# Splitting the experts' weights eight, six and four steps ahead of the end of the image pipeline instead of four, two and none

### What does this kernel compute?

```python
def _L0_ffn_ref(x, Wg, W1, b1, W2, b2):
    scores = softmax(mean(x, axis=1) @ Wg.T, axis=-1)       # per image
    sel = top_k(scores, 1)                                  # one of E = 3 experts
    h = gelu(einsum('bth,ehf->betf', x, W1) + b1, approximate=False)
    y = einsum('betf,efh->beth', h, W2) + b2
    return einsum('beth,be->bth', y, scores * one_hot(sel, E))

h = tokens(x)                                               # patches, layer norm, linear
h = h + attention(_layernorm(h))
h = h + _L0_ffn_ref(_layernorm(h), ...)
```

### Which lines change?

The calls that split expert e move from steps 60 + 2e to steps 56 + 2e, and to other places in the step. On ScalarE `expert_high` leaves the end of `norm_h1` for the end of `square_x`. On VectorE `expert_low` leaves the end of `residual` for the end of `stats_tokens`. On GpSimd `expert_stack` leaves the end of `root_h1`, where it ran in steps 61 + 2e, for the end of `sum_squares`. On SyncE the loads of experts 1 and 2 leave the end of `save_h1` in steps 60 and 62 for a place ahead of the stores in steps 57 and 59.

```diff
--- before.py
+++ after.py
@@ -381,9 +381,6 @@
                 wait(sp, h1_ready, im.upto(d))
                 sp.dma_start(h1_dram[n].rearrange("o p f -> (o p) f"),
                              h1[s].rearrange("p a b -> p (a b)")).then_inc(h1_saved[s], 16)
-                for e in (1, 2):
-                    if im.stands_at(B - 7 + 2 * e - d):
-                        load_expert(e)
 
             @of_image
             def save_y2(im, d):
@@ -426,6 +423,9 @@
                     load_weights()
                 if im.stands_at(0):
                     begin_experts()
+                for e in (1, 2):
+                    if im.stands_at(B - 9 + 2 * e):
+                        load_expert(e)
                 save_y2(im, -2)
                 save_h1(im, -1)
 
@@ -572,9 +572,6 @@
                 pool.tensor_tensor(rstd2, sh2, minus_half, ALU.pow).then_inc(ln2_rooted, 1)
                 wait(pool, ln2_rooted, im.upto(d))
                 pool.tensor_tensor(shift2, minus_mean2, rstd2, ALU.mult).then_inc(ln2_stat[2], 1)
-                for e in range(E):
-                    if im.stands_at(B - 5 + 2 * e - d):
-                        expert_stack(e)
 
             @of_image
             def sum_squares(im, d):
@@ -586,6 +583,9 @@
                 pool.tensor_tensor(xsq[:, 0], xsq[:, 0], xsq[:, 1], ALU.add).then_inc(xsq_fold[1], 1)
                 wait(pool, xsq_fold[1], im.upto(d))
                 pool.tensor_tensor(xsq_sum, xsq[:, 0], xsq[:, 2], ALU.add).then_inc(xsq_summed, 1)
+                for e in range(E):
+                    if im.stands_at(B - 5 + 2 * e - d):
+                        expert_stack(e)
 
             def step(im):
                 root_tokens(im, 1)
@@ -614,6 +614,9 @@
 
                 wait(act, xsq_summed, im.upto(d - 1))
                 act.activation(xsq, xcat[im.slot(d, 4)], ACT.Square).then_inc(xsq_ready, 1)
+                for e in range(E):
+                    if im.stands_at(B - 5 + 2 * e - d):
+                        expert_high(e)
 
             def high(psum, dst, scale, ready, prev_used, done, im, d):
 
@@ -703,9 +706,6 @@
                     last = act.activation(y2[:, j], h1[s][:, j], ACT.Identity, bias=shift2[:, j:j + 1],
                                           scale=rstd2[:, j:j + 1])
                 last.then_inc(y2_ready, 1)
-                for e in range(E):
-                    if im.stands_at(B - 6 + 2 * e - d):
-                        expert_high(e)
 
             @of_image
             def high_y2(im, d):
@@ -906,6 +906,9 @@
             @of_image
             def stats_tokens(im, d):
                 norm_stats(h0[im.slot(d, 4)], h0_ready, bn1, mv1, ln1_stat, im, d)
+                for e in range(E):
+                    if im.stands_at(B - 6 + 2 * e - d):
+                        expert_low(e)
 
             def low(psum, dst, scale, high_done, split, im, d):
                 wait(dve, high_done, im.upto(d))
@@ -1002,9 +1005,6 @@
                 dve.scalar_tensor_tensor(h1[s].rearrange("p a b -> p (a b)"), W[0:T, 0:2 * D], 1.0 / (S_ACT * S_W),
                                          h0[im.slot(d, 4)].rearrange("p a b -> p (a b)"),
                                          ALU.mult, ALU.add).then_inc(h1_ready, 1)
-                for e in range(E):
-                    if im.stands_at(B - 5 + 2 * e - d):
-                        expert_low(e)
 
             @of_image
             def stats_h1(im, d):
```

### Where does the old version spend its time?

One profiled execution on the slowest core, in us unless ns is written; L12 is line 12 of the kernel. 1 busy time (PEld: TensorE's weight loads), 2 busy tenths in 40 slices (PEclk: granted clock), 3 DMA queues, 4 the chain that ended last, 5 costly groups with the idle time before them and its releaser, 6 DMA issues.

```text
span 1509.6 us, 45829 instructions
## 1 busy us (share of the span) xinstructions
PE 1427.9 (95%) x15528; PEld 1176.7 (78%) x15528; DVE 1116.1 (74%) x3327; ACT 1063.7 (70%) x2569; POOL 853.6 (57%) x914
## 2 busy tenths in 40 slices
PE   2799999999999999999999999999766999999998
PEld 2577777777777777777777777777545999999998
DVE  7377777777777777777777777776736777777777
ACT  0378888888888888888888888887633555555554
POOL 7778878878888888888888888872100000000000
PEclk7699999999999999999999999999857999999999
DMA  5422332332432332323323333320112233333332
GB/s 196 132 77 92 124 96 88 122 96 87 125 93 90 123 92 91 121 92 93 120 92 96 117 92 98 114 60 20 57 56 56 83 89 88 88 84 83 86 88 76
DMA packets 75920, 142.53 MB, mean 94 GB/s; under 512 B 10519, under 2 KB 58585, under 8 KB 75835
## 3 DMA queue, kind: packets, MB, share of 16 engines
q1 hardware_dynamic: 75868, 141.87, 30.8%
HBM read 109.72 MB, written 32.11 MB: 94 GB/s over the span
## 4 chain that ended last, share of the span: by engine, by line
PE 92%; POOL 3%; DVE 2%; ACT 1%; issue 1%; DMA 1%; SPq 0%; POOLq 0%; DVEq 0%; ACTq 0%
PE bank L1193 25%; PE bank L1219 17%; PE bank L1435 13%; PE bank L1320 10%; PE bank L1297 7%; PE bank L1280 5%; PE bank L1184 5%; PE bank L1332 3%; PE bank L1242 2%; PE bank L1364 2%; PE bank L1342 1%; PE bank L1230 1%; POOL arena L518 1%; POOL arena L537 1%; POOL arena L529 1%
## 5 line engine op out<-in xcount | busy, mean ns | idle before, releaser
L1193 PE MATMUL bank<-arena 128*128 128x196 f16 (+5 forms) x3200 | 433.1, 269 | 6.0 <-DVE arena L913 3.1
L681 ACT ACTIVATE arena<-bank 98x392 f32<-98x392 f32 x768 | 355.0, 499 | 108.4 <-PE bank L1297 108.4
L1193 PEld LDWEIGHTS bank<-arena 128*128 128x128 f16 (+3 forms) x3200 | 295.1, 108 | 95.9 <-issue 43.7
L1219 PE MATMUL bank<-arena 128*98 128x193 f32 x1536 | 276.7, 337 | 0.0
L1219 PEld LDWEIGHTS bank<-arena 128*98 128x98 f32 x1536 | 255.5, 170 | 2.5
L1435 PE MATMUL bank<-arena 128*98 128x192 f16 x2304 | 221.0, 246 | 0.0
L1435 PEld LDWEIGHTS bank<-arena 128*98 128x98 f16 x2304 | 198.8, 124 | 0.0
L518 POOL TENSOR_TENSOR arena<-arena 128x1260 f32<-128x1260 f32 x64 | 184.5, 2883 | 6.9 <-DMA arena<-in_own 6.9
L775 ACT ACTIVATE arena<-arena 128x392 f16<-128x392 f32 x192 | 101.8, 530 | 103.8 <-PE bank L1435 103.7
L537 POOL TENSOR_TENSOR arena<-arena 128x1176 f32<-128x1176 f32 x64 | 174.0, 2718 | 0.3
L1320 PE MATMUL bank<-arena 98*32 98x196 f32 x3072 | 157.7, 339 | 0.0
(11 more groups left out here) (120 smaller groups left out, 2350.7 us busy)
## 6 DMA issues: line engine op xcount, KB each, us to landing
arena<-in_opposite SPq DMA_DIRECT2D x64, 675.0 KB, 4.5
arena<-in_own SPq DMA_DIRECT2D x64, 588.0 KB, 5.6
h_scratch<-arena SPq DMA_DIRECT2D x64, 147.0 KB
arena<-h_scratch SPq DMA_DIRECT2D x64, 147.0 KB
out<-arena SPq DMA_DIRECT2D x64, 147.0 KB
y_scratch<-arena SPq DMA_DIRECT2D x128, 49.0 KB, 1.9
y_scratch<-arena SPq DMA_DIRECT2D x64, 98.0 KB, 2.1
arena<-y_scratch SPq DMA_DIRECT2D x64, 98.0 KB, 2.4
```

The lines of the kernel that those rows point to most:

```text
L681: last = act.activation(prob[h], S[h % 2][0:T, 0:2 * G], ACT.Exp, scale=HD ** 0.5 / (S_QK * S_QK))
L1193: last = pe.matmul(dst, left(x_half, w_half, chunk, slice(0, rows)), right(x_half, w_half, chunk, slice(0, rows)), start=(n == 0), stop=(n ...
L1219: last = pe.matmul(X[0:T, j * (D + 1):(j + 1) * (D + 1)], xcat[s][:, c, j * T:(j + 1) * T], tok_full[:, c], start=(c == 0), stop=(c == CB ...
```

### How fast was the old version?

| what | value |
|---|---|
| time, median of 3 runs | 1509.61 us (1506.45 to 1511.24) |
| the profiled execution | 1511.42 us; its span 1509.6 us |
| busy, share of the span | PE 95%, PEld 78%, DVE 74%, ACT 70%, POOL 57% |
| chain that ended last | PE 92%, POOL 3%, DVE 2%, ACT 1% |
| an undisturbed step, stretch 1022.20 to 1038.30 us | 16.10 us: PE busy 16.10, ACT 13.33, DVE 12.39; granted clock 1.00 |
| stretch 1038.30 to 1062.00 us | PE busy 21.65 of 23.70; granted clock 0.86 |
| stretch 1109.50 to 1149.50 us | PE busy 15.05 of 40.00; granted clock 0.50 |
| one expert's split on ACT | L607 1.47 us, L608 1.15 us |

### What happened to the run time?

About level: a run takes 0.35% more time than it did.

The changed kernel took 1516.08 us (median, 1512.90 to 1520.99) and the kernel before 1511.08 us (1506.37 to 1515.05): a ratio of 1.0035, 95% interval 1.0023 to 1.0047. The change makes the kernel 5 us slower.

A forecast was written before the change was run, and what follows sets the result against it. TensorE was taken to bound the kernel around the change. Splits costing 27.7 us would be replaced by 23.5 us, 4 us less, with perhaps 1 us more from a steadier drain: 1505 us, range 1494 to 1516.

The forecast's parts named there:

- the splits in the old steps: Steps 60, 62 and 64 before: 13.2 us lost for expert 0, 14.5 us for experts 1 and 2, together 27.7 us.
- a full step has no slack: Undisturbed full step: 16.10 us with TensorE busy in all of it, so whatever holds TensorE lengthens the step by as much.
- ScalarE's hold of TensorE: Split behind the values and square: transposes after the last query and key split have 0.5 us slack; some 2 us lost.
- VectorE's hold: VectorE's 4.82 us of split ahead of the subtraction that the projection waits for, nearly no slack: 4.5 us lost.
- the slow stretch: TensorE's lower clock after the first hold, overlapping VectorE's work at little more cost: 7 to 8.5 us an expert in all.
- The drain was to give back 14.5 us: Steps 62 and 64: experts 1 and 2 free 2.43 us on ScalarE and 4.82 us on VectorE each time.
- a steadier course: In the drain: a steadier drain may give another 1 us.
- strongest way to a slower kernel: Clock falls after both holds of every expert, 12.5 us each: 37.5 us replace 27.7 and the kernel takes 1519 us.

### Why was the prediction wrong?

The prediction said 1505 us and faster; the kernel became 5 us slower, at 1516 us. Its account: the splits in the old steps cost 27.7 us (13.2 for expert 0 in the full pipeline, 14.5 for experts 1 and 2 in the drain, the steps in which the pipeline runs empty), and in the new steps they cost 23.5 us. Measured were 25.7 and 30.3 us.

**The main cause.** The splits of experts 1 and 2 were moved from the drain, where removing them gave back 12.5 us together, into full steps, where TensorE has no idle time to hide them. The three splits cost 12.2, 9.1 and 8.9 us in steps 56, 58 and 60, where before one split in a full step cost 13.2 us. With the calls moved to the new steps alone, in their old places, the stretch from step 56 to the second phase became 9.2 us longer, and the kernel took 1523.2 us against 1512.4. With the calls moved to the new places alone, in the old steps, the stretch became 8.8 us shorter, and the kernel took 1504.0 us.

**What held.** That a full step has no slack (16.10 us, TensorE busy throughout) held: the undisturbed steps between the splits kept their 16.10 us, and nothing was made up. The price of ScalarE's hold of TensorE, put at some 2 us, was measured at 1.76. That of VectorE's hold, put at 4.5 us, was measured at 4.81 in steps 58 and 60; without VectorE's part of the split these steps cost only 2.3 us each.

**The step that failed.** Onto these two holds, 6.5 us an expert, the prediction put little for the clock: it would fall behind ScalarE's hold, and "the slow stretch then overlaps VectorE's work and costs little more: 7 to 8.5 us an expert." That this stretch is covered was right: the clock was low behind ScalarE's hold in step 58 and not in step 60, and VectorE's 4.81 us came out the same in both. But behind VectorE's hold the clock was low in all three steps (it fell anew in 56 and 60, and in 58 it had not risen), and there nothing covered it: 2.8, 2.5 and 2.4 us in steps 56, 58 and 60, 7.6 us in all, where the prediction left some 1.3 us for each (23.5 / 3 less 6.5). TensorE had stood idle for 6.06, 1.96 and 4.75 us ahead of the projection there, and the projection's twelve products took 2.15 to 2.16 us each time instead of 1.19.

**The term that was missing.** In step 56 VectorE's split met the sums with which GpSimd adds up the input of later images, and waited 2.9 us for them. Before, the splits began in step 60, when GpSimd had added up its last image, so the rows of before could not show this for the split. With all three splits four steps earlier each met the sums, each cost 12.1 us, and the kernel took 1524.6 us. Together the clock (3.6 us above what was left for it), the sums (2.9), VectorE's hold (0.9 more) and ScalarE's (0.7 less) make up 6.7 of the 6.8 us by which 30.3 exceeds 23.5.

**The size of the gain.** The drain was to give back 14.5 us and perhaps 1 us more by a steadier course; it gave 12.5. ScalarE's split was counted at 2.43 us twice. In step 62 its removal gave 1.16 us, because VectorE's norm of queries and keys was the next to hold the transposes. In step 64 it had run partly beside transposes of TensorE that the chain needed anyway, and its removal gave 1.3 us: from the start of those transposes to ScalarE's next operation on the chain pass 0.95 instead of 2.28 us.

**The other side.** The prediction's strongest way to a slower kernel was a clock falling after both holds of every expert, at 12.5 us each and 1519 us. That the measured 1516 us lies near it is partly chance. The clock was low behind both holds in steps 56 and 58, but behind ScalarE's hold it cost nothing, and step 58 cost 9.1 us; step 56 came to 12.2 us through GpSimd's sums.

### What carries over to other kernels?

Work that several engines share out in their queues costs what the engine that bounds the stretch then waits. In a full pipeline that is the length of each hold beyond its slack, with what a slower TensorE clock adds behind the hold, and it was not made up later; here 9 to 12 us for each split. In a drain it is only what lies on the chain: here 6 us for each split in the old places and 4 in the new ones. So before moving work out of a drain, price it in the step that is to take it. Place and step can be chosen apart: here the new places alone made the kernel 8 us faster.

### What did the runs show of the hardware that was not expected?

- A VectorE operation with two SBUF inputs waited until a running GpSimd sum had ended, whatever its own size: 1.99 us for one on two elements that takes 0.16 us alone, 2.81 us for one that takes 0.95 us alone. It went both ways: GpSimd's sum of 2.16 us took 2.75.
- A short idle time of TensorE lowered its clock at one time and not at another. In ten full steps ScalarE's split stood in its new place, and each time TensorE stood idle twice ahead of the transposes of queries and keys, for about 0.45 and for 1.05 us by the rows. A low clock followed in four of them (steps 56 and 58 of the changed kernel, step 60 with the new places alone, step 56 with all splits four steps earlier: 32 products in 2.82 to 2.84 us instead of 1.54) and not in the other six, among them all three of the kernel without VectorE's part of the split. Why it fell in some and not in others stays open.
